# A vision-transformer block in 22 row groups on one core: shifted scores at four row places, one exponential from PSUM, a later output projection, and a new order of pass one

**Trace summary.** One profiled execution on the slowest core, in us unless ns is written; L12 is line 12 of the kernel. 1 busy time (PEld: TensorE's weight loads), 2 busy tenths in 40 slices (PEclk: granted clock), 3 DMA queues, 4 the chain that ended last, 5 costly groups with the idle time before them and its releaser, 6 DMA issues.

```text
span 314.5 us, 8115 instructions
## 1 busy us (share of the span) xinstructions
PE 278.4 (89%) x3095; PEld 222.9 (71%) x3095; DVE 242.8 (77%) x590; ACT 185.4 (59%) x326; POOL 198.0 (63%) x264
## 2 busy tenths in 40 slices
PE   7689999999999999999999999999999999436773
PEld 4568688779778778787887897797787767324442
DVE  3348677879888889788888888797887866667882
ACT  4337764773684575576557647736834752079972
POOL 4444967977976976986887779779666765100000
PEclk9799999999999999999999999999999999955555
DMA  7702030030020020110200300300000000002332
GB/s 241 229 19 87 0 91 3 2 89 0 2 90 2 6 83 3 46 45 2 75 16 0 90 2 1 89 2 2 3 1 2 2 0 2 1 3 58 87 89 77
DMA packets 8068, 12.91 MB, mean 41 GB/s; under 512 B 1600, under 2 KB 4318, under 8 KB 8030
## 3 DMA queue, kind: packets, MB, share of 16 engines
q1 hardware_dynamic: 8030, 12.39, 13.8%
HBM read 9.97 MB, written 2.42 MB: 39 GB/s over the span
## 4 chain that ended last, share of the span: by engine, by line
PE 37%; ACT 24%; issue 21%; DVE 4%; ACTq 0%; POOL 0%; POOLq 0%; DVEq 0%
PE bank L376 13%; ACT probs_high L734 6%; ACT probs L734 5%; PE scores L522 4%; PE bank L505 3%; PE scores L491 3%; PE bank L413 3%; PE scores L527 3%; ACT ln L675 2%; ACT ln_high L688 2%; ACT x_high L669 2%; ACT q_full L700 2%; PE bank L537 2%; ACT ffn_t L796 2%; DVE y_fp L1251 1%
## 5 line engine op out<-in xcount | busy, mean ns | idle before, releaser
L916 POOL TENSOR_TENSOR probs_low<-probs,probs_high 111x888 f16<-111x888 f32 (+1 forms) x44 | 79.6, 1830 | 12.0 <-ACT probs_high L734 12.0
L1034 DVE TENSOR_REDUCE row_max<-scores 111x8 f32<-111x888 f32 (+1 forms) x44 | 46.0, 1046 | 4.8 <-PE scores L527 4.5
L734 ACT ACTIVATE probs<-scores 111x888 f32<-111x888 f32 (+1 forms) x44 | 39.7, 903 | 10.3 <-PE scores L491 10.3
L734 ACT ACTIVATE probs_high<-scores 111x888 f16<-111x888 f32 (+1 forms) x44 | 39.9, 906 | 0.0
L877 POOL TENSOR_TENSOR var_eps<-mean_var,eps_col 111x1 f32<-111x1 f32 (+1 forms) x44 | 8.9, 203 | 46.2 <-DVE mean_var L999 23.3
L376 PE MATMUL bank<-w_tok_high,x_high 128*111 128x256 f32 (+1 forms) x120 | 35.3, 294 | 0.5 <-DVE h L991 0.5
L376 PE MATMUL bank<-w_tok_high,x_low 128*111 128x256 f32 (+1 forms) x120 | 33.5, 280 | 0.0
L376 PE MATMUL bank<-w_tok_low,x_high 128*111 128x256 f32 (+1 forms) x120 | 33.5, 279 | 0.0
L894 POOL TENSOR_TENSOR x_low<-x_sb,x_high 128x666 fp32r<-128x666 f32 (+1 forms) x20 | 31.3, 1567 | 2.7 <-ACT x_high L669 2.7
L1067 DVE TENSOR_REDUCE weighted<-bank 111x68 f32<-111x204 f32 (+1 forms) x88 | 27.4, 361 | 5.7 <-PE bank L413 5.6
L721 ACT ACTIVATE attn_high<-bank 128x222 fp32r<-128x222 f32 (+1 forms) x22 | 7.7, 348 | 36.6 <-PE bank L460 36.6
(11 more groups left out here) (149 smaller groups left out, 812.0 us busy)
## 6 DMA issues: line engine op xcount, KB each, us to landing
x_sb<-x_groups SPq DMA_DIRECT2D x22, 333.0 KB, 3.0
out<-h SPq DMA_DIRECT2D x10, 192.0 KB
w_tok_sb<-w_tok SPq DMA_DIRECT2D x2, 384.0 KB, 4.1
out<-h SPq DMA_DIRECT2D x10, 30.0 KB
w_k_sb<-w_k SPq DMA_DIRECT2D x1, 256.0 KB, 7.7
w_q_sb<-w_q SPq DMA_DIRECT2D x1, 256.0 KB, 7.9
w_v_sb<-w_v SPq DMA_DIRECT2D x1, 256.0 KB, 7.9
w_ffn_sb<-w_ffn SPq DMA_DIRECT2D x1, 256.0 KB, 5.4
```

The lines of the kernel that those rows point to most:

```text
L734: ins = act.activation(dst[:, :, 0:n].rearrange("p (j s) t -> p j s t", j=2), scores[b][0:n, :, 0:4 * ROWS].rearrange("p j (s t) -> p j s ...
L916: pool.tensor_tensor(slots_of(probs_low, b, n), probs[0:n, part, 0:n], slots_of(probs_high, b, n), ALU.subtract).then_inc(probs_low_ready, 1)
L1034: dve.tensor_reduce(row_max[0:n, :, 4 * b:4 * (b + 1)], scores[b][0:n, :, 0:4 * ROWS].rearrange("p j (s t) -> p j s t", s=4)[:, :, :, 0:n] ...
```

**Old kernel.**

| what | before |
| --- | --- |
| median of 3 runs | 316.06 us |
| profiled execution, its own time | 316.63 us |
| its span in the trace | 314.5 us |
| TensorE busy | 278.4 us (89%) |
| VectorE busy | 242.8 us (77%) |
| GpSimd busy | 198.0 us (63%) |
| ScalarE busy | 185.4 us (59%) |
| chain of waits: TensorE, ScalarE, issue, VectorE | 37%, 24%, 21%, 4% |
| granted TensorE clock, 252 to 268 us; 268 to 276; 276 to the end | 1.00; 0.92; 0.50 |

**Reference program.**

```python
y = einsum('npd,ed->npe', patches, W) + b + positional_embedding(256)
h = concat([cls_tok, y])                       # 64 x 37 x 256
# attention, 16 heads of 16, causal within an image, on layernorm(h)
k, q, v = (layernorm(h) @ W.T / sqrt(256) for W in (W_key, W_query, W_value))
weight = softmax(where(causal, q @ k.T / sqrt(16), -inf))
h = h + (weight @ v) @ W_proj.T / sqrt(256)
# feed-forward layer on layernorm(h), both sides scaled to fp8 by their largest magnitude over all rows
h = h + ((fp8(layernorm(h)) @ fp8(weight).T) * scales + bias).astype(bfloat16)
```

**Modification.**

- Shifted scores: the loop over the two score tiles `b` moves inside, so that four consecutive products have their factors at rows 0, 32, 64 and 96, where two stood at 0 and 32 (and later two at 64 and 96). The mask products of both tiles come first, then all score products.
- The exponential reads PSUM once. Its fp16 part is a copy of the fp32 result in SBUF, and the next plain scores wait for the first read only (`exp_read`).
- The output projection of a group runs one step later, in front of the plain scores and not between them, and it alternates between banks 1 and 2. Keys and queries exchange their banks, and the turned layernorms move to bank 2 and to the end of even steps.
- Second statistics and second layernorm follow one and two steps later. The order of VectorE's, ScalarE's and GpSimd's lists changes in every step.
- At the end of pass one the eight zero products ahead of the turned attention are left out in the last steps, with three in one step.

```diff
--- before
+++ after
 AWAIT_PROBS = 5
 AWAIT_LOW_PROBS = 4
-AWAIT_DIVIDE = 8
+AWAIT_DIVIDE = 3
...
@@ -476,60 +478,63 @@
                 pe.wait_ge(q_low_ready, g + 1)
                 pair, p = q // 2, q % 2
                 products = [(k_high[pair], q_high[pair]), (k_high[pair], q_low[pair]), (k_low[pair], q_high[pair])]
-                for b in range(2):
-                    for s in range(4):
+                for s in range(4):
+                    for b in range(2):
                         at = (b * 4 + s) * ROWS
                         for j in range(2):
                             tile = slice(TILE * j, TILE * (j + 1))
                             pe.matmul(scores[b][:, j, s * ROWS:(s + 1) * ROWS],
                                       aux_keys_wide[tile, at:at + WIDE], aux_bf[tile, :],
                                       start=(s == 0), stop=False, skip_group_check=True)
-                    for half in range(HALVES):
-                        for k, (ks, qs) in enumerate(products):
+                for half in range(HALVES):
+                    for k, (ks, qs) in enumerate(products):
+                        for b in range(2):
                             for j in range(2):
                                 r = 32 * (2 * b + j)
                                 mm = pe.matmul(heads_of(b, j, half, n),
                                                ks[r:r + 32, half, p, 0:n], qs[r:r + 32, p, half, :, :],
                                                start=False, stop=(half == 1 and k == 2), skip_group_check=True)
-                    mm.then_inc(shifted_done, 1)
+                            if half == 1 and k == 2:
+                                mm.then_inc(shifted_done, 1)
 
             def output_projection(g):
                 n = rows_of(g)
                 if isinstance(g, int) and g == 0:
                     pe.wait_ge(proj_weights_ready, 1)
                 pe.wait_ge(attn_low_ready, g + 1)
-                wait(pe, q_copied, groups(g + 3))
+                if g % 2:
+                    wait(pe, q_copied, groups(g + 5))
+                else:
+                    wait(pe, k_copied, groups(g + 4))
+                wait(pe, h2_added, g)
                 products = [(attn_high, w_proj_high), (attn_high, w_proj_low), (attn_low, w_proj_high)]
                 for k, (xs, ws) in enumerate(products):
                     for c in range(HALVES):
-                        mm = pe.matmul(bank[1][0:n, 0:DIM], xs[:, c, 0:n], ws[:, c, :],
+                        mm = pe.matmul(bank[1 + g % 2][0:n, 0:DIM], xs[:, c, 0:n], ws[:, c, :],
                                        start=(c == 0 and k == 0), stop=(c == HALVES - 1 and k == 2))
                 mm.then_inc(proj_done, 1)
 
-            def plain_scores(g, p):
-
-                n = rows_of(g)
-                pe.wait_ge(q_plain_ready, g + 1)
-                pe.wait_ge(k_parity_ready, g + 1)
-                for b in range(2):
-                    if b == 1 and runs(g, -2):
-                        output_projection(g - 2)
-                    if b == 1 and isinstance(g, int) and g == 1:
-                        keep_busy(bank[1], AWAIT_EXP)
-                    wait(pe, exp_done, 2 * g - 1 + b)
+            def plain_scores(g, p, b):
+
+                n = rows_of(g)
+                if b == 0:
+                    pe.wait_ge(q_plain_ready, g + 1)
+                    pe.wait_ge(k_parity_ready, g + 1)
+                elif isinstance(g, int) and g == 1:
+                    pe.wait_ge(k_copied, 2)
+                    keep_busy(bank[1], AWAIT_EXP)
+                wait(pe, exp_read, 2 * g - 1 + b)
+                for j in range(2):
+                    tile = slice(TILE * j, TILE * (j + 1))
+                    pe.matmul(scores[b][0:n, j, 0:4 * ROWS], plain_queries[tile, 0:n],
+                              plain_keys[tile, :, :], start=True, stop=False, skip_group_check=True)
+                for half in range(HALVES):
                     for j in range(2):
-                        tile = slice(TILE * j, TILE * (j + 1))
-                        pe.matmul(scores[b][0:n, j, 0:4 * ROWS], plain_queries[tile, 0:n],
-                                  plain_keys[tile, :, :], start=True, stop=False, skip_group_check=True)
-                    for half in range(HALVES):
-                        for j in range(2):
-                            r = 32 * (2 * b + j)
-                            mm = pe.matmul(heads_of(b, j, half, n),
-                                           q_plain[r:r + 32, half, p, 0:n], k_parity[r:r + 32, p, half, :, :],
-                                           start=False, stop=(half == 1), skip_group_check=True)
-                    mm.then_inc(scores_done, 1)
-                if p == 1 and runs(g, 1):
-                    turn_layernorms(g + 1)
+                        r = 32 * (2 * b + j)
+                        mm = pe.matmul(heads_of(b, j, half, n),
+                                       q_plain[r:r + 32, half, p, 0:n], k_parity[r:r + 32, p, half, :, :],
+                                       start=False, stop=(half == 1), skip_group_check=True)
+                mm.then_inc(scores_done, 1)
...
                     if tail and i < GROUPS:
-                        pe.wait_ge(k_copied, GROUPS)
+                        pe.wait_ge(q_copied, GROUPS)
+                        pe.wait_ge(h2_added, i - 2)
                         keep_busy(bank[2], AWAIT_PROBS)
                     if runs(i, -1):
-                        weighted_values(i - 1, 1, PV_FIRST)
-                        if tail:
-                            keep_busy(bank[2], AWAIT_LOW_PROBS)
-                        weighted_values(i - 1, 1, PV_SECOND)
+                        weighted_values(i - 1, 1 - p, PV_FIRST)
                     if runs(i, 0):
                         turn_max(i)
                     if runs(i, 3):
                         patches(i + 3, 1)
+                    if runs(i, -1):
+                        if tail and i < GROUPS:
+                            pe.wait_ge(h2_added, i - 2)
+                            keep_busy(bank[1 if p else 2], AWAIT_LOW_PROBS)
+                        weighted_values(i - 1, 1 - p, PV_SECOND)
+                    if runs(i, 0):
+                        shifted_scores(i, q)
+                    if runs(i, -2):
+                        output_projection(i - 2)
+                    if runs(i, 1):
+                        values(i + 1, 1 - p)
+                    if runs(i, 1):
+                        plain_scores(i + 1, 1 - p, 0)
+                    if runs(i, 1):
+                        plain_scores(i + 1, 1 - p, 1)
+                    if tail and i == GROUPS:
+                        pe.wait_ge(h2_added, i - 2)
+                        keep_busy(bank[1 if p else 2], AWAIT_DIVIDE)
+                    if runs(i, -1):
+                        turn_attention(i - 1)
+                    if isinstance(i, int) and i == -2:
+                        pe.wait_ge(consts_loaded, 32)
+                        keep_busy(scores[1][:, 0, :], AWAIT_LAYERNORM)
+                    if runs(i, 2):
+                        turn_layernorms(i + 2)
                 else:
-                    if runs(i, -1):
-                        weighted_values(i - 1, 0, PV_FIRST)
-                        if tail:
-                            keep_busy(bank[2], AWAIT_LOW_PROBS)
+                    if runs(i, 0):
+                        turn_max(i)
+                    if runs(i, -1):
+                        weighted_values(i - 1, 1 - p, PV_FIRST)
                     if isinstance(i, int) and i == -1:
                         keep_busy(scores[1][:, 0, :], AWAIT_PARTS)
...
-                    if runs(i, -1):
-                        weighted_values(i - 1, 0, PV_SECOND)
                     if runs(i, 1):
                         keys(i + 1, 1)
-                    if runs(i, 0):
-                        turn_max(i)
                     if runs(i, 1):
                         queries(i + 1)
-                if tail and i <= GROUPS:
-                    keep_busy(bank[2], AWAIT_DIVIDE)
-                if runs(i, -1):
-                    turn_attention(i - 1)
-                if runs(i, 0):
-                    shifted_scores(i, q)
-                if runs(i, 1):
-                    values(i + 1, 1 - p)
-                if not runs(i, 1) and runs(i, -1):
-                    output_projection(i - 1)
-                if isinstance(i, int) and i == -2:
-                    pe.wait_ge(consts_loaded, 32)
-                    keep_busy(scores[1][:, 0, :], AWAIT_LAYERNORM)
-                    turn_layernorms(0)
-                if isinstance(i, int) and i == -1:
-                    turn_masks()
-                    pe.wait_ge(masks_ready, 2)
-                if runs(i, 1):
-                    plain_scores(i + 1, 1 - p)
+                    if runs(i, -1):
+                        if tail and i < GROUPS:
+                            pe.wait_ge(h2_added, i - 2)
```

(253 more changed lines are left out.)

58 lines of the change are left out of this document (15 added, 43 removed).

**Effect.** Faster: a run takes 3.2% less time than it did.

| what | before | after |
| --- | --- | --- |
| median | 316.85 us (4 runs) | 306.91 us (4 runs, 306.06 to 307.47) |
| ratio to before, 95% interval | | 0.9677 (0.9623 to 0.9731) |
| span of the profiled execution | 314.5 us | 305.1 us |
| TensorE busy | 278.4 us | 258.1 us |
| VectorE busy | 242.8 us | 251.0 us |

The span is 9.4 us shorter: 12.7 us off the steady part, 1.75 us back at the end of pass one, and 1.5 us back at the start. The last seems no work of the change: the second half of the token weights was rounded at 7.70 us and not at 6.05, when its DMA had landed, and all behind it is later by about as much.

A forecast was written before the change was run, and what follows sets the result against it. TensorE was taken to bound the steady part. Terms of 0.8 and 0.5 us a pair gave 13 us in ten pairs, 11 kept after VectorE's waits, about 1 lost ending pass one: net 10, so 306 us, range 296 to 315.

The forecast's parts named there:

- That TensorE sets the pace: Steady part of pass one: TensorE is busy 21.91 of 22.70 us a pair, so work taken from its list shortens the time.
- the shifted-score term: Shifted scores on TensorE: four row places and one start-up of mask and product blocks save 0.4 us a group, 0.8 a pair.
- The idle time: TensorE in the steady part: 0.5 of 0.79 us idle a pair goes, mainly plain scores waiting for the second exponential.
- VectorE's load: Steady part: VectorE, at 19.49 of then 21.4 us a pair, costs new waits, so 11 of 13 us are kept.
- The end of pass one: Later projection and second layernorms leave VectorE about 1 us more there; the zero matmuls taken away give nothing.
- The rival: New order makes TensorE wait for late maxima or exponentials, 0.5 us a group, last steps at half clock: 320 us; slower 0.12.

**Why the prediction was right in its time and wrong in two of its terms.**

**The main cause.** In the steady part TensorE's list sets the pace, and the block of shifted scores fell from 2.23 to 1.30 us for each of 22 groups, because four products at four row places start in the time that two took. With the two row places put back and the rest of the change kept, the kernel took 324.75 us in place of 306.91, and a pair of groups at the full clock 22.04 us in place of 20.34. The gain passes through only with the other parts: the four places alone made the old kernel slower, 332.76 us; the scores read twice in the new kernel, one tile after the other, gave 356.91 us; the places and the single read in the old order of the lists gave 328.59 us. So no part is worth a time by itself. The single read alone (317.94 us) and the new order with the single read but two row places (324.75 us) bring no gain; they take away waits that the shorter block otherwise runs into. The new order entirely alone was not tried, nor were its moves tried one by one.

**That TensorE sets the pace** was right where nothing disturbs a pair of groups. Late in the pass it went from 22.20 to 20.34 us, by 1.86 us, with 2 x 0.93 us off TensorE's list. The kernel after with two row places takes 22.04 us, so the places have 1.70 of it and the rest of the change 0.16.

**The step that failed first: the size of the shifted-score term.** What four row places save was put at 0.4 us a group, since the weight loads of a round of products seemed to follow one another, 0.18 us for four. It measured 0.93 us. Four loads with 111 columns took 0.18 us where two had taken 0.17, and the next round began 0.10 us later, so rounds of four kept the pace of pairs: 0.62 us saved by six rounds in place of twelve, and the other 0.31 goes with one start of masks and products in place of two. The difference between 37 and 111 columns was read as the cost of each load in a row; it shows only how long a load lasts. The Trainium skill's page "TensorE: Matmul & The Clock Gate" (Part 3, "What overlaps and what doesn't") states that weight loads overlap with running products only where the row group differs. The trace differs from the "only": in the kernel after, loads for products over all 128 rows begin at 205.03 us, while the products that began at 204.82, over the same rows, run to 205.31.

**The step that failed second: the idle time.** Half a microsecond of the 0.79 us in which TensorE idled in a pair was expected to go; in the quiet pair 0.72 us is left of 0.75 before, and over the whole steady part the idle time rose from 8.48 to 15.60 us. The wait of the plain scores for the exponential (5.7 us in some nine pairs) did go, as said, but in the same groups TensorE now waits for layernorms (4.4 us), row maxima (1.4 us) and other results of VectorE. With the single read alone, in the old order, it was the same: the wait for the exponential vanished, and 4.8 us of waiting for layernorms came.

**The two errors nearly cancel, and that is luck.** The estimate was 0.8 + 0.5 = 1.3 us a pair, 13 us in ten, less 2 us for VectorE's load. The runs have about 20 us off TensorE's list (22 x 0.93; its busy time in the steady part fell by 19.8 us) and 7.1 us of new idle time, and so 12.7 us. Four quiet pairs, the eight steps from 152.62 to 233.75 us, gained 7.6 us with no new idle time; the last two steps gained 1.7 us with 3.1 us of new idle time, and the first eleven only 3.3 us with 4.2 us of it. Quiet steps take 10.06 to 10.28 us, but the early one from 98.60 to 110.63 took 12.03. There TensorE had waited 0.84 us for a layernorm, the granted clock fell to 0.50 for about 3 us, and VectorE was busy 11.21 us. Others were long at the full clock: from 55.60 to 66.59 us TensorE idled 1.45 of 10.99 us. How much of this is VectorE's load was not tried apart.

**The end of pass one** was put at 1 us more; it took 1.75 us more, from the last shifted block to the largest magnitude. That the zero products left out there bring nothing was argued and not tried apart.

**The rival** was that the new order would make TensorE wait for maxima or exponentials now ready late, and lose its clock. Its mechanism is real: the kernel after with two row places waits up to 0.80 us for row maxima and falls to half clock in five steps (324.75 us), and the old kernel with the four places alone waits 1.25 us for the exponential in every second step, falls to half clock behind it and takes 332.76 us. With zero products in that wait the granted clock stayed at 1.00 and the time was 322.86 us. In the change itself the early release of the score banks and the order of the lists together prevent most of it; the early step with its wait of 0.84 us shows what remains. The Trainium skill's page "TensorEngine Tiling (Array Packing)" (Performance Considerations, "PSUM Bottleneck") warns that tiling speeds up TensorE but not the emptying of PSUM; the trace of the kernel with the places alone, whose score banks are read twice, agrees: TensorE waits 20.7 us for the second exponential from 58 to 251 us.

**What to carry to other kernels.**

A block that gets shorter on the engine that sets the pace is worth at most its length, and here it was worth something only together with an earlier release of its buffers and the new order of the lists; look for the wait that will end last next, and move that in the same change. Judge the parts of such a change together: here the two parts tried alone cost 1 and 16 us, three pairs of parts cost 8 to 40, and the whole gained 10. And see what a wait on TensorE does to its clock in the stretch behind it before pricing the wait at its length.

**What the runs showed of the hardware.**

- Products at four row places with 32 rows, 111 weight columns and 222 columns of data start four every 0.10 us; at two places two every 0.10 us, so the time for a round did not change.
- A wait of 1.25 us, with TensorE busy 0.23 and 0.51 us in two successive microseconds, was followed by some 3.3 us at half the clock (1.2 GHz). With five zero products in the gap it stayed at 1.00 and the kernel took 322.86 us in place of 332.76, though in every second step the plain scores then started 0.5 us later.
